# Heads and normalised inputs spread to stacked rows by direct SBUF transfers; constants by transfer

### What does this kernel compute?

```python
x_smooth = (ewma(x_emb) + reversed_ewma(x_emb)) * 0.5      # x_emb = diff(x) @ W_ve.T + b_ve; x is (64, 32, 250)
h = x_smooth @ W_lin.T + b_lin                             # (64, 250, 128)
q, k, v = split_heads(layernorm(h) @ w_qkv.T)              # 8 heads of 16
attn = softmax(q @ k.T / 4 + recency_bias)
h = h + (attn @ v) @ w_out.T + b_out
n = layernorm(h)                                           # a router picks 2 of 8 experts for each of 64 rows
h = h + sum_over_chosen(g_e * gelu(gelu(n @ w1[e] + b1[e]) @ w2[e] + b2[e]))
```

### Which lines change?

The parts of a row go from the tile `parts` straight to the stacks in six transfers in SBUF, four after the high parts and two after the low ones; the normalised inputs go straight from `xq` and `xe` to their rows. The order of the 128 input rows within a group becomes channel first, row of the group second. The constant rows of the stacks, the identity and the table `diag` in bfloat16, and the rows of ones are transferred from constants that the host has packed. The loads of the beginning have another order and finer semaphores, the chain of the weights' products another order, and a small exponential runs first on ScalarE. The input work of a group runs one iteration earlier, and the loads of the router's and experts' biases stand after the pipeline.

```diff
+    rows = np.stack([np.tile(qrows, (1, NH)), np.tile(krows, (1, NH))], axis=1)[ROWS_DOT:ROWS_ALL]
+    return (np.ascontiguousarray(np.concatenate(tables, axis=1)),
+            bf16_pairs(np.concatenate([ident, diag.reshape(D, -1)], axis=1)),
+            bf16_pairs(rows.reshape(ROWS_ALL - ROWS_DOT, -1)), bf16_pairs(np.repeat(parts[ROWS_X:ROWS_IN, 3:], 2 * U * T, axis=1)))
...
-        scratch = [nc.dram_tensor(f"scratch{i}", (4, D, T), BF16, kind="Internal").ap() for i in range(2)]
-        xq_dram = [nc.dram_tensor(f"xq_dram{i}", (D, 2, 2, T), BF16, kind="Internal").ap() for i in range(2)]
-        xe_dram = [nc.dram_tensor(f"xe_dram{i}", (D, 2, T), BF16, kind="Internal").ap() for i in range(2)]
...
-            sp.dma_start(const, consts).then_inc(s_const, 16)
-            sp.dma_start(identf[:], consts[:, 0:D]).then_inc(s_const, 16)
-            sp.dma_start(x_raw[:], x_group(0)).then_inc(s_x, 16)
             sp.dma_start(w_ve_wide[:].rearrange("p (q c) -> p q c", q=U),
                          W_ve.rearrange("d (o c) -> d o c", o=1).broadcast_to([D, U, C])).then_inc(s_w, 16)
             sp.dma_start(w_linT[:], W_lin_T).then_inc(s_w, 16)
-            sp.dma_start(b_ve_col[:], b_ve.rearrange("(d o) -> d o", o=1)).then_inc(s_w, 16)
-            sp.dma_start(b_lin_row[:], b_lin.partition_broadcast(D)).then_inc(s_w, 16)
-            sp.dma_start(w_qkv[:], w_qkv_T).then_inc(s_wo, 16)
-            sp.dma_start(b_out_row[:], b_out.partition_broadcast(D)).then_inc(s_wo, 16)
+            sp.dma_start(x_raw[:], x_group(0)).then_inc(s_x, 16)
+            sp.dma_start(b_ve_col[:], b_ve.rearrange("(d o) -> d o", o=1)).then_inc(s_b, 16)
+            sp.dma_start(b_lin_row[:], b_lin.partition_broadcast(D)).then_inc(s_b, 16)
+            sp.dma_start(identf[:], consts[:, 0:D]).then_inc(s_ident, 16)
+            sp.dma_start(const, consts[:, D:]).then_inc(s_const, 16)
+            sp.dma_start(own[:], consts[:, 2 * D:2 * D + U]).then_inc(s_const, 16)
+            sp.dma_start(w_qkv[:], w_qkv_T).then_inc(s_wq, 16)
+            sp.dma_start(b_out_row[:], b_out.partition_broadcast(D)).then_inc(s_wq, 16)
...
+            def fill(r):
+                sp.dma_start(stacks[ROWS_DOT:ROWS_ALL, r, :, :, :].rearrange("p w h t -> p (w h t)").bitcast(F32),
+                             stack_rows).then_inc(s_rows[r], 16)
+            def stack(row):
+                sp.wait_ge(s_qkh, row.count())
+                for which, to, part in ((0, 1, 1), (0, 2, 1), (1, 0, 2), (1, 1, 2)):
+                    sp.dma_start(stacks[to * HD:(to + 1) * HD, row.slot, which, :, :],
+                                 parts[:, part, :]).then_inc(s_stack[row.slot], 16)
+                sp.wait_ge(s_qkl, row.count())
+                for which, to, part in ((0, 0, 0), (1, 2, 3)):
+                    sp.dma_start(stacks[to * HD:(to + 1) * HD, row.slot, which, :, :],
+                                 parts[:, part, :]).then_inc(s_stack[row.slot], 16)
...
+            def normed_rows(group):
+                sp.wait_ge(s_xqh, group + 1)
+                if group >= 2:
+                    sp.wait_ge(s_v, U * (group - 1))
+                to = xq_rows[:, group % 2, :, :]
+                for n in (0, 2):
+                    sp.dma_start(to[n * C:(n + 1) * C], xq[:, 0, 0, :]).then_inc(s_xqr[group % 2], 16)
+                sp.dma_start(to[ROWS_X:ROWS_X + 3], xq[0:3 * U, 0, 1, :]).then_inc(s_xqr[group % 2], 16)
+                sp.wait_ge(s_xql, group + 1)
+                sp.dma_start(to[C:2 * C], xq[:, 1, 0, :]).then_inc(s_xqr[group % 2], 16)
+                sp.dma_start(to[ROWS_X + 3:ROWS_IN], xq[0:U, 1, 1, :]).then_inc(s_xqr[group % 2], 16)
...
+            next_x(1)
             sp.dma_start(w_out[:], w_out_T).then_inc(s_wo, 16)
             sp.dma_start(wrf[:, 0:1], attn_w).then_inc(s_wo, 16)
             sp.dma_start(wrf[:, 1:1 + E], gate_w).then_inc(s_wo, 16)
+            fill(0)
+            sp.dma_start(bf_consts[:].bitcast(F32), consts16).then_inc(s_bf, 16)
+            sp.dma_start(xe_rows[ROWS_X:ROWS_IN, :, :, :].rearrange("p a u t -> p (a u t)").bitcast(F32),
+                         ones_rows).then_inc(s_ones, 16)
+            normed_rows(0)
+            for r in range(1, RING):
+                fill(r)
+            def iteration(i):
+                here, new, nxt, done = (i.plus(k) for k in (5, 3, 1, -2))
+                if new.exists:
+                    stack(new)
+                if nxt.exists:
+                    max_rows(nxt)
+                if begins_group(here) and here.group > 0:
+                    normed_rows(here.group)
+                if done.exists:
+                    spill(done)
+                if begins_group(new):
+                    parts_of_x_rows(new.group)
+                if begins_group(here) and 0 < here.group < B // U - 1:
+                    next_x(here.group + 1)
+                if i.u == 6 and (not i.static or i.first // L + 1 < E):
+                    load_expert(i.first // L + 1)
+            run_pipeline(iteration)
...
-            def parts_out(row):
-                sp.wait_ge(s_qkh, row.count())
-                sp.wait_ge(s_qkl, row.count())
-                sp.dma_start(scratch[row.u % 2].rearrange("g p t -> p g t"), parts[:]).then_inc(s_parts[row.slot], 16)
-            def stack(row):
-                sp.wait_ge(s_parts[row.slot], dma_count(row, 1))
-                for which, to, first, n in ((0, 0, 0, 2), (1, 0, 2, 1), (0, 2, 1, 1), (1, 1, 2, 2)):
-                    sp.dma_start(stacks[to * HD:(to + n) * HD, row.slot, which, :, :],
-                                 scratch[row.u % 2][first:first + n].rearrange("g (d h) t -> g d (h t)", d=HD)
-                                 ).then_inc(s_stack[row.slot], 16)
...
-            def normed_out(group):
-                sp.wait_ge(s_xql, group + 1)
-                if group >= 2:
-                    sp.wait_ge(s_xqr[group % 2], 80 * (group // 2))
-                sp.dma_start(xq_dram[group % 2], xq[:]).then_inc(s_xqw, 16)
-            def normed_rows(group):
-                sp.wait_ge(s_xqw, 16 * (group + 1))
-                if group >= 2:
-                    sp.wait_ge(s_v, U * (group - 1))
-                of = xq_dram[group % 2].rearrange("(u c) h k t -> k h c u t", u=U)
-                to = xq_rows[:, group % 2, :, :]
-                for n, part in enumerate((0, 1, 0)):
-                    sp.dma_start(to[n * C:(n + 1) * C], of[0, part]).then_inc(s_xqr[group % 2], 16)
-                sp.dma_start(to[ROWS_X:ROWS_X + 3], of[1, 0, 0:3]).then_inc(s_xqr[group % 2], 16)
-                sp.dma_start(to[ROWS_X + 3:ROWS_IN], of[1, 1, 0:1]).then_inc(s_xqr[group % 2], 16)
...
-            next_x(1)
-            normed_out(0)
-            normed_rows(0)
-            sp.wait_ge(s_keep, 3 + 2 * RING)
-            def iteration(i):
-                ahead, new, nxt, done = i.plus(4), i.plus(3), i.plus(1), i.plus(-2)
-                begins = begins_group(ahead) and ahead.group > 0
-                if begins:
-                    normed_out(ahead.group)
-                if new.exists:
-                    parts_out(new)
-                if nxt.exists:
-                    max_rows(nxt)
-                if begins:
-                    normed_rows(ahead.group)
-                if new.exists:
-                    stack(new)
-                if done.exists:
-                    spill(done)
-                if begins_group(new):
-                    parts_of_x_out(new.group)
-                if begins_group(new.plus(-1)):
-                    parts_of_x_rows(new.group)
-                if begins and ahead.group + 1 < B // U:
-                    next_x(ahead.group + 1)
-                if i.u == 6 and (not i.static or i.first // L + 1 < E):
-                    load_expert(i.first // L + 1)
-            run_pipeline(iteration)
...
-            act.wait_ge(s_const, 32)
+            act.wait_ge(s_prep, 1)
+            act.activation(warm[:], keep[:], ACT.Exp)
...
+            act.copy(emb_x[:].rearrange("p (c u) -> p c u", u=U),
+                     ps_in[:, 2 * D:3 * D].rearrange("p (u c) -> p c u", u=U)).then_inc(s_wv, 1)
...
-            ones_rows = part_rows[3][ROWS_X:D, :].broadcast_to([D - ROWS_X, 2 * U * T])
-            act.copy(xe_rows[ROWS_X:D, :, :, :].rearrange("p a u t -> p (a u t)"), ones_rows).then_inc(s_keep, 1)
-            for r in range(RING):
-                act.copy(stacks[:, r, 1, :, :], wide(k_rows, NH)).then_inc(s_keep, 1)
-            act.wait_ge(s_pv, 6)
+            act.wait_ge(s_pv, 4)
...
-                    act.wait_ge(s_parts[row.plus(-1).slot], dma_count(row.plus(-1), 1))
+                    act.wait_ge(s_stack[row.plus(-1).slot], dma_count(row.plus(-1), 6))
...
-            dve.tensor_copy(identb[:], identf[:]).then_inc(s_keep, 1)
-            dve.tensor_copy(diag[:].rearrange("p a t -> p (a t)"), const[:, D:D + NT * P]).then_inc(s_keep, 1)
-            for r in range(RING):
```

(154 more changed lines are left out.)

26 lines of the change are left out of this document (7 added, 19 removed).

### What does the profiler show before the change?

One profiled execution on the slowest core, in us unless ns is written; L12 is line 12 of the kernel. 1 busy time (PEld: TensorE's weight loads), 2 busy tenths in 40 slices (PEclk: granted clock), 3 DMA queues, 4 the chain that ended last, 5 costly groups with the idle time before them and its releaser, 6 DMA issues. The chain is left out here.

```text
span 1113.6 us, 29533 instructions
## 1 busy us (share of the span) xinstructions
PE 1012.6 (91%) x10088; PEld 827.0 (74%) x10088; DVE 874.6 (79%) x1978; ACT 756.5 (68%) x1841; POOL 185.4 (17%) x322
## 2 busy tenths in 40 slices
PE   2389999999999999999999999959999999999997
PEld 1267777777777777777777777738888888888886
DVE  3568878878868878878878868538888888888886
ACT  2247777777767777777677767727777777777775
POOL 3024124124224124124124212000000000000000
PEclk8579999999989999999999989959999999999999
DMA  2333433433432433433433432100111111111111
GB/s 59 84 87 93 118 101 96 117 104 96 120 102 84 118 109 88 120 105 86 116 109 93 120 97 74 34 28 23 48 49 48 49 49 49 49 49 48 48 48 38
DMA packets 108028, 87.76 MB, mean 79 GB/s; under 512 B 57568, under 2 KB 100584, under 8 KB 107888
## 3 DMA queue, kind: packets, MB, share of 16 engines
q1 hardware_dynamic: 107888, 85.88, 28.3%
HBM read 46.42 MB, written 38.91 MB: 77 GB/s over the span
## 5 line engine op out<-in xcount | busy, mean ns | idle before, releaser
L735 DVE TENSOR_REDUCE mx<-ps_s 125x2 f32<-125x500 f32 x512 | 335.1, 672 | 124.1 <-PE ps_s L898 121.8
L575 ACT ACTIVATE pt<-ps_st 125x500 f32<-125x500 f32 x512 | 296.7, 596 | 128.2 <-PE ps_st L923 125.9
L898 PE MATMUL ps_s<-stacks 96*125 96x250 bf16 x1024 | 203.9, 282 | 49.1 <-DMA stacks<-scratch 39.3
L1126 ACT ACTIVATE hid<-ps_h,b_sel 128x250 f32<-128x250 f32 x512 | 198.1, 470 | 60.1 <-PE ps_h L1266 59.6
L921 PE MATMUL ps_st<-stacks 100*125 100x250 bf16 x1024 | 235.9, 283 | 0.6 <-ACT pt L575 0.3
L923 PE MATMUL ps_st<-diag,identb 125*125 125x125 bf16 x1024 | 200.6, 221 | 0.0
L1266 PE MATMUL ps_h<-xt_all,ws 128*128 128x250 bf16 x1536 | 186.8, 271 | 0.0
L1276 PE MATMUL ps_e<-hid_h,ws 128*128 128x250 bf16 x1024 | 185.1, 270 | 0.2 <-DVE hid_l L1199 0.2
L921 PEld LDWEIGHTS ps_st<-stacks 100*125 100x125 bf16 x1024 | 141.7, 138 | 29.1 <-issue 14.4
L1266 PEld LDWEIGHTS ps_h<-xt_all,ws 128*128 x1536 | 149.9, 98 | 16.0 <-issue 0.2
L1199 DVE TENSOR_TENSOR hid_l<-hid,hid_h 128x1000 bf16<-128x1000 f32 x128 | 153.7, 1201 | 4.4
(11 more groups left out here) (176 smaller groups left out, 1369.1 us busy)
## 6 DMA issues: line engine op xcount, KB each, us to landing
scratch<-parts SPq DMA_DIRECT2D x64, 250.0 KB, 3.3
stacks<-scratch SPq DMA_DIRECT2D x128, 125.0 KB, 2.7
stacks<-scratch SPq DMA_DIRECT2D x128, 62.5 KB, 2.7
h_rows<-h_all SPq DMA_DIRECT2D x64, 125.0 KB
h_ring<-h_rows SPq DMA_DIRECT2D x64, 125.0 KB
out_h<-out_sb SPq DMA_DIRECT2D x64, 125.0 KB
wf<-in_w SPq DMA_DIRECT2D x16, 256.0 KB, 3.1
xq_dram<-xq SPq DMA_DIRECT2D x16, 250.0 KB, 2.4
```

The costliest lines, as they stand in the source:

```text
L575: act.activation(pt[0:P, h, :, :].rearrange("p a t -> p (a t)"), ps_st[h % 2][0:P, 0:NT * T], ACT.Exp, scale=LAMBDA).then_inc(s_exp, 1)
L735: dve.tensor_reduce(mx[0:P, h * NT:(h + 1) * NT], ps_s[h % 2][0:P, 0:NT * T].rearrange("p (a t) -> p a t", a=NT), AX_X, ALU.max).then_inc( ...
L898: last = pe.matmul(ps_s[h % 2][0:P, t * T:(t + 1) * T], head(0, row, h, ROWS_MAX, t * P, P), head(1, row, h, ROWS_MAX, 0, T), start=True, ...
L1126: last = act.activation(hid[:, k, c, :], ps_h[2 * k + half][:, j * T:(j + 1) * T], ACT.Gelu, bias=b1_sel[:, c, k, b:b + 1])
```

### What were the times without the change?

| | before |
|---|---|
| median of 3 runs | 1113.65 us (1111.14 to 1128.72) |
| the profiled execution: time, span | 1115.71 us, 1113.6 us |
| busy: PE, DVE, ACT, POOL | 1012.6, 874.6, 756.5, 185.4 us |
| in 0 to 60 us: PE busy, granted clock by 22 us, after | 21.7 us; 0.97, 0.50 |
| in 60 to 680 us: PE, DVE, ACT busy, granted clock | 579.1, 502.6, 443.6 us; 0.98 |
| in 740 to 1113 us: PE busy, granted clock | 362.7 us; 0.98 |
| DMA: packets, bytes | 108028, 87.76 MB |

### What was expected?

TensorE was taken as the limit in the attention stage, idling mostly for the stacks' transfers. 1113.65 - 23 (those waits) - 9 (beginning) + 1 (router loads) = about 1083 us; predicted 1082 us, range 1066 to 1100.

### Faster or slower?

The edit saved 4.0% of the run time.

The kernel after takes 1066.9 us (median of 4 runs, 1066.26 to 1067.25) against 1113.5 us before; the measured ratio is 0.9599, with a 95% interval of 0.9568 to 0.9630 (the two medians alone give 0.9581). The medians are 46.6 us apart, the spans of the profiled executions, 1113.6 and 1064.5 us, 49.1 us.

| stretch of the profiled execution | before, us | after, us | gained |
|---|---|---|---|
| start to the first score matmul | 44.02 | 35.06 | 8.96 |
| from there to row 1's router copy | 60.89 | 53.78 | 7.11 |
| row 1's to row 55's router copy | 563.86 | 532.58 | 31.28 |
| row 55's to row 63's (the last) | 66.41 | 64.56 | 1.85 |
| from there to the end (experts) | 378.42 | 378.52 | -0.10 |

The account below looks back on a forecast made before the run.

Parts of the forecast that it names:

- The main cause: Attention stage: four of six direct transfers go once high parts exist, group's after the row's; most of 29.4 us goes.
- The waits in the attention stage: TensorE's first score matmuls wait 29.4 us, 32 times, for transfers to the stacked rows; 23 us gained.
- waits that move to VectorE: Attention stage: about 6 us of the 29.4 us kept as waits, since VectorE is full in group iterations.
- The queue held up by a late group: Issuing queue in attention: waits 38.4 us, 15 times, for a group's normalised inputs, the next row's scratch write behind that.
- The beginning: Before the first score matmul at 44.02 us: some 11 us gained, less about 2 us for fills, leaving 9 us.
- the casts: Beginning: VectorE casts into the stacks stand 4.5 us in front of the first q/k product.
- the shorter trip: Beginning: the read-back of scratch is issued 3.5 us after the write.
- the weights' chain: Beginning: first weight product waits until 7.87 us for four loads, two will do; chain about 3 us shorter.
- the fills: Beginning: new constant fills, 1.6 MB, may hold up the first row by about 2 us.
- The end: End of the kernel: the router loads moved there may cost 1 us.
- The other side: Attention rows: six transfers of 500-byte pieces slower, TensorE waits about 1 us in 64 rows; about 1139 us; chance 0.05.

### Why was the prediction right?

The forecast was 1082 us, 1066 to 1100, faster; the measured 1066.9 us lie 0.9 us inside the lower edge of the range. The direction and the cause held, the size was too small: 31 us of gain were forecast, 46.6 us measured. That the range held is close to luck. Two things were left out of the sum, what the waits do to TensorE's clock (about 9 us) and the stretch behind the first scores (7.1 us). The size also hangs on the kernel before: beside the experiments it took 1105.1 and 1106.4 us (medians), 7 to 8 us less than beside the change. Whether its clock falls less often there isn't known, since its one profile is from beside the change.

**The main cause.** The heads' direct path gained most: with the heads alone sent through DRAM again, and all else as changed, the kernel takes 1095.3 us, 28.4 us more. The stretch from the end of row 1 to the end of row 55 in the attention phase (rows 1 to 55 below), 563.9 us in the kernel before and 532.6 us in the kernel after, then takes 554.1 us, with 21.2 us of TensorE's waits for the stacks back. That is 21.5 of the 31.3 us gained there. The direct path works by two things together. One trip instead of two puts the stacks in place in time; and four of a row's six transfers are issued while the low parts are still being made. With all six issued after the low parts TensorE still doesn't wait for the stacks, but the kernel takes 1116.3 us, more than before, because the transfer of the row's maximum then stands behind 3.8 us of issuing and TensorE waits 33.0 us for it. Whether an early start would have helped with the trip through DRAM kept wasn't run.

**The waits in the attention stage.** The prediction took 23 us from the 29.4 us of waits for the stacks and kept 6 us as waits that move to VectorE. That part held: in rows 1 to 55 TensorE's waits for the stacks and inputs go from 24.3 us to none, those for VectorE grow by 2.7 us, and 21.6 us are gained. But the stretch gained 31.3 us. The term was mis-sized: it counted the waits and not what they do to TensorE's clock, which in the kernel before fell to half three times in that stretch, for 17.1 us in all, each time within 1.6 us after such a wait. The three iterations took 14.06, 12.27 and 14.00 us where 10.4 us are usual, about 9 us more. 21.6 and 9 us make up nearly all of the 31.3 us.

**The queue held up by a late group.** The prediction gave it as a second reason for the late stacks. By itself it isn't one: with the row put in front of the group in the queue of the kernel before, and nothing else, the time rises by 7.8%, since then the group's inputs are late and the clock falls in nearly every group; with only the input work one iteration earlier it doesn't move (ratio 1.0036). With all paths direct the earlier input work is worth 10.0 us in rows 1 to 55: put back one iteration, TensorE waits 12.9 us for the normalised rows. Two ways through the runs give the same 31.3 us: first the direct paths at the old time of the input work (21.3 us), then the earlier work (10.0 us); or first the inputs direct and early with the heads still through DRAM (9.8 us), then the heads' direct path (21.5 us). Part of the 9.8 us is the clock, at its low level for 17.1 us of rows 1 to 55 before and for 3.4 us there; how much the inputs' direct path gives by itself isn't shown.

**The beginning.** The forecast was 4.5 us for the casts, 3.5 us for the shorter trip and 3 us for the weights' chain, less 2 us for the fills: 9 us. The first scores came 8.96 us earlier, and the terms come near too. The casts gone gave 5.1 us and the weights' chain 3.9 us (its last step on VectorE ends at 29.1 us before, at 25.2 us after). The shorter trip and the fills cancel: from the first q/k product to the first scores it takes 9.76 us before and 9.78 us after, and 7.19 us with the casts back and the fills gone, so the trip gave 2.6 us and the fills in front of it cost 2.6 us. Left out was what follows: another 7.1 us up to the end of row 1. There TensorE's waits fall from 8.8 to 5.4 us, those for transfers from 6.6 to 1.3 us (the longest was one of 3.12 us for a row's stacks), and its clock leaves the low level at 53.6 instead of 71.9 us. Behind the first scores 21.2 us of its busy time lie at the low level before and 15.2 us after, which at half the clock is worth about 3 us, by an estimate from these two numbers. How the 7.1 us split wasn't measured apart.

**The end.** 1 us was set aside for the router loads moved behind the pipeline. From the last row's router copy to the end it takes 378.4 us before and 378.5 us after: nothing.

**The other side.** Six transfers in 500-byte pieces were feared to be slower than the two trips. They aren't: the median from issue to landing is 2.6 us, as long as one of the two old trips (2.7 us for the reads, 3.3 us for the write in front of them), and TensorE waits for none of them in rows 1 to 55, although packets under 512 bytes rose from 57568 to 74680; the DMA queue's share of the 16 engines fell from 28.3% to 22.5%. The Trainium skill, page "DMA: Bandwidth & Descriptors", section "Why small descriptors are slow (HBM only)", says that transfers between SBUF and SBUF don't suffer the penalty of small descriptors. This trace agrees as far as it goes: in rows 1 to 55 a packet of 500 bytes takes a median of 27 ns, and one of 4000 bytes, as in the reads of the kernel before, 204 ns, about as much for each byte.

### What carries over to other kernels?

When TensorE is the limit and waits for a transfer now and then, price the wait together with the clock it may lose: 21.6 us of waits came with about 9 us of lost clock here. Read the granted clock right behind the longest waits. A round trip through DRAM that only changes the layout can go from SBUF to SBUF, but count the issuing queue's time for each piece, issue what can go before the last producer is done, and look at what stands behind it in the queue. Before reordering a shared queue, ask what then comes late in place of what came early.

### What did the runs show of the hardware that was not expected?

Short waits were enough to lose the clock. In the kernel before, the first fall of the attention stage follows a stretch of 3.5 us in which TensorE was busy for 2.0 us (waits of 1.29 and 0.22 us), and lasts 6.8 us. Not every such wait is followed by a fall: behind one of 1.62 us, which ends at 533.7 us, the clock stays up. In the kernel with only the queue's order changed, the clock's records show it at half 15 times between the beginning and the last rows, 14 of them for 10.2 us and one for 3.4 us, and iterations of 17.3 to 18.1 us in place of some 10.4 us; the mean granted clock over the span is 0.906, against 0.971 in the kernel after. The Trainium skill, page "TensorE: Matmul & The Clock Gate", section "HAM oscillation — how this bites in real kernels", describes this pattern, waits for DMA after which the clock has to rise again each time; these traces agree in the pattern, with single waits there of at most 2.8 us.

Issuing is a cost of its own. A transfer from SBUF to the 16 rows of a part occupies SyncE's queue for 0.62 us (2.49 us for four), a read from the scratch about 0.43 us (1.71 us for four). Issuing six takes 3.8 us, longer than the 2.6 us that one takes to land. The Trainium skill, page "DMA: Bandwidth & Descriptors", section "Issuing engines are not separate DMA queues", calls the time of issuing usually small relative to the transfer. For one transfer here it is 0.62 of 2.6 us, about a quarter; for six in one queue it adds up: with all six issued after the low parts, the row's maximum was ready at 333.31 us and its transfer was issued at 335.48 us.
